# One-hots with the nodes innermost and a slot-major count matrix in a graph network

**Profiler page.** The page is one execution under the profiler, slowest core; times in us unless marked ns, Lnnn a source line. Parts: engine busy times, 40 slices in busy tenths (PEclk is TensorE's granted clock), DMA queues, the critical chain, the costliest instruction groups (busy, mean ns, idle before and its releaser), DMA issues.

```text
span 4459.7 us, 92238 instructions
## 1 busy us (share of the span) xinstructions
PE 3581.7 (80%) x33723; PEld 2952.2 (66%) x33723; DVE 2753.6 (62%) x4359; ACT 699.9 (16%) x1305; POOL 2494.0 (56%) x2285
## 2 busy tenths in 40 slices
PE   5878777588888488888557998985989895779987
PEld 4777776577777377777456887875878785334443
DVE  5777776699999779999855555543555553221112
ACT  1222222000000000000012333331333332000000
POOL 3888887577777577777635555555555555000000
PEclk9888887599999699999768999996999997879979
DMA  2343343132232123232121222222222224744445
GB/s 81 112 121 111 113 117 99 30 78 79 75 81 76 27 74 80 76 81 75 34 63 56 82 81 87 77 74 52 77 86 82 83 84 152 277 182 173 176 162 212
DMA packets 223334, 438.90 MB, mean 98 GB/s; under 512 B 77434, under 2 KB 156990, under 8 KB 223240
## 3 DMA queue, kind: packets, MB, share of 16 engines
q1 hardware_dynamic: 127813, 413.58, 27.0%
q0 software_dynamic: 73152, 21.24, 4.6%
q10 hardware_dynamic: 22275, 2.77, 0.4%
HBM read 302.34 MB, written 134.90 MB: 98 GB/s over the span
## 4 chain that ended last, share of the span: by engine, by line
PE 45%; POOL 22%; issue 14%; DVE 13%; DMA 3%; DVEq 1%; SPq 1%; ACT 1%; POOLq 0%; ACTq 0%
POOL rows L659 19%; PE ps L926 14%; PE ps L1109 10%; PE ps L941 8%; PE ps L981 4%; POOL ends L684 3%; PE ps L971 2%; DVE tmp L1234 2%; DVE msg L1258 2%; PE ps L863 2%; PE ps L920 2%; DVE msg L1265 2%; DVE hot_src L1568 1%; PE ps L1091 1%; DMA rows<-table,slot 1%
## 5 line engine op out<-in xcount | busy, mean ns | idle before, releaser
L659 POOL DMA_INDIRECT rows<-tableR,slot x1156 | 1372.7, 1187 | 837.6 <-DVE slot L1194 359.2
L926 PE MATMUL ps<-x,hot_src 125*128 125x128 bf16 (+1 forms) x17748 | 1485.8, 240 | 0.0
L926 PEld LDWEIGHTS ps<-x,hot_src 125*128 125x128 fp8e4 x17748 | 1339.1, 104 | 36.8
L659 POOL DMA_INDIRECT rows<-table,slot x952 | 910.1, 956 | 363.9 <-issue 299.1
L1210 DVE TENSOR_REDUCE rows<-ps 128x32 f32<-128x288 f32 (+1 forms) x816 | 421.3, 517 | 781.2 <-PE ps L926 768.9
L997 PE MATMUL ps<-wn,attr 97*128 97x256 bf16 x4896 | 619.7, 278 | 174.8 <-DVE prod L1258 153.9
L920 PE MATMUL ps<-away,code 128*128 128x144 bf16 x1972 | 485.3, 246 | 218.0 <-DVE hot_src L1568 132.8
L997 PEld LDWEIGHTS ps<-wn,attr 97*128 97x128 bf16 x4896 | 468.3, 99 | 274.1 <-issue 211.2
L1109 PE MATMUL ps<-wide,xs 125*48 125x480 bf16 (+2 forms) x1500 | 458.1, 465 | 74.9 <-DVEq L1731 74.9
L941 PE MATMUL ps<-tmp 128*128 128x125 bf16 x1440 | 383.6, 401 | 114.0 <-DVE tmp L1234 114.0
L920 PEld LDWEIGHTS ps<-away,code 128*128 128x128 fp8e4 x1972 | 220.7, 112 | 269.4 <-issue 229.7
(11 more groups left out here) (299 smaller groups left out, 3501.3 us busy)
## 6 DMA issues: line engine op xcount, KB each, us to landing
wide<-adj SPq DMA_DIRECT2D x45, 3000.0 KB, 10.3
hot_src<-hots SPq DMA_DIRECT2D x68, 624.0 KB
attr<-hiddens SPq DMA_DIRECT2D x68, 576.0 KB
sums<-flat SPq DMA_DIRECT2D x170, 192.0 KB, 1.9
hot_src<-hots SPq DMA_DIRECT2D x68, 480.0 KB
hots<-hot_src SPq DMA_DIRECT2D x34, 768.0 KB, 3.7
adj<-attr SPq DMA_DIRECT2D x30, 750.0 KB, 3.3
adj<-ends SPq DMA_DIRECT2D x30, 750.0 KB, 3.2
```

The lines of the kernel that those rows point to most:

```text
L659: pool.indirect_dma_start(out=rows[h][:, c, 0:p.width], out_offset=None, in_=p.table[:, :], in_offset=bass.IndirectOffsetOnAxis(ap=slot[h] ...
L926: i = nc.tensor.matmul(o[:, c, :, q0:q0 + qn], hot_src[h][0:PN, at:at + P], x3[:, d, j, :, q0:q0 + qn], start=False, stop=(j == 2 and d == ...
```

**Timings so far.**

- median of three runs: 4468.01 us (4467.26 to 4468.28)
- profiled execution: 4461.45 us, span 4459.7 us
- PE busy: 3581.7 us (80%)
- DVE busy: 2753.6 us (62%)
- POOL busy: 2494.0 us (56%)
- ACT busy: 699.9 us (16%)
- chain that ended last: PE 45%, POOL 22%, issue 14%, DVE 13%
- of it, fills (L941): 8%
- of it, streamed matmuls (L1109): 10%
- of it, item one-hots (L1234): 2%
- `wide<-adj` loads: 45 of 3000.0 KB, 10.3 us to landing

**Reference program.**

```python
row = jnp.concatenate([edge_index[0], loops])
col = jnp.concatenate([edge_index[1], loops])
...
norm = deg_inv_sqrt[row] * deg_inv_sqrt[col]

def gcn_layer(h, W, b):
    h = h @ W
    msg = norm[:, None] * h[row]
    agg = jax.ops.segment_sum(msg, col, num_segments=N)
    return agg + b
h = jax.nn.relu(gcn_layer(x, W1, b1))
h = jax.nn.relu(gcn_layer(h, W2, b2))
return gcn_layer(h, W3, b3)
...
x = _layernorm(x + _L0_gnn_ref(...))   # one matrix per edge type, GRU
x = _layernorm(x + _L1_gnn_ref(...))   # one matrix per edge, GRU, twice
x = _layernorm(x + _L2_gnn_ref(...))   # mean per relation, twice
x = _layernorm(x + _L3_gnn_ref(...))   # three convolutions, above
```

**Modification.** The item one-hots turn from (node, item) to (item, node), so that one item's 128 or 125 values lie in a row; the constant 0 to 127 is no longer repeated 12 times and is broadcast over the items, and the key is broadcast along the innermost axis. A fill's counts go to PSUM, the staging tile, `adj` and the streamed tile as (slot, item, destination) instead of (item, slot, destination). For one slot a group of four blocks then holds four runs of 120 elements, where it held 96 runs of 5. The instructions, their number and the bytes moved stay as they were, and so do the loops and semaphores.

```diff
-        hot_p = [tmp_all[...].bitcast(bf16).rearrange("p (n i) -> p n i", i=SUB)
+        hot_p = [tmp_all[...].bitcast(bf16).rearrange("p (i n) -> p i n", i=SUB)
-        hot_d = [tmp_all[...].bitcast(bf16).rearrange("p (n i) -> p n i", i=SUB)
+        hot_d = [tmp_all[...].bitcast(bf16).rearrange("p (i n) -> p i n", i=SUB)
-        upto = prod[...].rearrange("p a b c -> p (a b c)")[:, 0:P * SUB // 2].bitcast(bf16).rearrange(
-            "p (n i) -> p n i", i=SUB)
+        upto = prod[...].rearrange("p a b c -> p (a b c)")[:, 0:P // 2].bitcast(bf16)
...
-        wide = [sb(f"wide{k}", [P, GC, Q, D], bf16) for k in range(NA)]
+        wide = [sb(f"wide{k}", [P, GB, Q, BI * D], bf16) for k in range(NA)]
...
-        fill_ps = ps[:, 3584:3584 + FILL * PN].rearrange("p (i n) -> p i n", i=FILL)
+        fill_ps = ps[:, 3584:3584 + FILL * PN].rearrange("p (q i d) -> p q i d", q=Q, i=FILL)
...
-                    sp.dma_start(wide[n % NA][:, :, :, :].rearrange("p (b i) q d -> p b (i q d)", b=GB),
+                    sp.dma_start(wide[n % NA][:, :, :, :].rearrange("p b q n -> p b (q n)"),
...
-                    pool.iota(upto, pattern=[[1, P], [0, SUB]], base=0, channel_multiplier=0,
+                    pool.iota(upto, pattern=[[1, P]], base=0, channel_multiplier=0,
...
-                                        staged[h][:, g * FILL * PN:(g + 1) * FILL * PN].rearrange("p (i n) -> p i n", i=FILL),
+                                        staged[h].rearrange("p (q i d) -> p q i d", q=Q, i=BI)[:, :, g * FILL:(g + 1) * FILL, :],
                                         fill_ps, ACT.Copy).then_inc(b_left, 1)
...
-                    m = nc.tensor.matmul(fill_ps[:, i, :], hot_p[k][:, :, i0 + i], hot_d[k][:, :, i0 + i],
+                    m = nc.tensor.matmul(fill_ps[:, :, i, :], hot_p[k][:, i0 + i, :], hot_d[k][:, i0 + i, :],
                                          start=True, stop=True)
...
-                    n = o.shape[1]
-                    i = V.tensor_tensor(o, upto[:, 0:n, :],
-                                        item_keys[:, at, a, k * SUB:(k + 1) * SUB].broadcast_to([P, n, SUB]), ALU.is_equal)
+                    n = o.shape[2]
+                    i = V.tensor_tensor(o, upto[:, 0:n].unsqueeze(1).broadcast_to([P, SUB, n]),
+                                        item_keys[:, at, a, k * SUB:(k + 1) * SUB].rearrange("p b i -> p (b i)").unsqueeze(
+                                            2).broadcast_to([P, SUB, n]), ALU.is_equal)
```

More of the change, by code:

```diff
@@ L249, in build @@
         item_off = lin_all[:, 0:NK * (TAB + F)].rearrange("p (k e) -> p k e", k=NK)[:, :, 0:CE]
-        hot_p = [tmp_all[:, 1518 * k:1518 * k + P * SUB // 2].bitcast(bf16).rearrange("p (n i) -> p n i", i=SUB)
+        hot_p = [tmp_all[:, 1518 * k:1518 * k + P * SUB // 2].bitcast(bf16).rearrange("p (i n) -> p i n", i=SUB)
                  for k in range(2)]
-        hot_d = [tmp_all[:, 1518 * k + P * SUB // 2:1518 * (k + 1)].bitcast(bf16).rearrange("p (n i) -> p n i", i=SUB)
+        hot_d = [tmp_all[:, 1518 * k + P * SUB // 2:1518 * (k + 1)].bitcast(bf16).rearrange("p (i n) -> p i n", i=SUB)
                  for k in range(2)]
-        upto = prod[:, :, :, :].rearrange("p a b c -> p (a b c)")[:, 0:P * SUB // 2].bitcast(bf16).rearrange(
-            "p (n i) -> p n i", i=SUB)
+        upto = prod[:, :, :, :].rearrange("p a b c -> p (a b c)")[:, 0:P // 2].bitcast(bf16)
         staged = [attr2[:, 1, 1024:1024 + Q * D * BI // 2].bitcast(bf16), ends_all[:, 0:Q * D * BI // 2].bitcast(bf16)]
```

**Outcome.** Faster: a run takes 1.0% less time than it did.

The changed kernel takes 4424.39 us (median of 4 runs, 4420.84 to 4434.66) against 4468.15 us: a ratio of 0.990 (95% interval 0.988 to 0.992). It is faster by 44 us, 1.0%, where 182 us were forecast. The profiled execution has a span of 4432.9 us against 4459.7 us.

The account below looks back on a forecast made before the run. The prediction took TensorE to carry the builds' chain and full DMA engines to bound the first and third convolutions. 4468 - 88 (builds) - 94 (convolutions) = 4286 us, range 4205 to 4375 us.

Parts of the forecast that it names:

- the builds: Builds in the last two edge passes: 227 us relieved on TensorE, less 97 and 42 us for one-hots, saves 88 us.
- Fills of contiguous one-hots: Builds, TensorE: with contiguous one-hots a fill of four matmuls takes about 0.28 us, not 0.91; 360 fills save 227 us.
- Slower one-hots: Builds, VectorE: a one-hot takes 1.75 us, not 0.94; two before the first fill add 1.6 us per half-step, 97 us.
- The second pair of one-hots: Builds: the other two one-hots, after the third pick, come out in part, 0.7 us per half-step, 42 us.
- What follows a wait on TensorE: Builds: after two waits instead of one, nine picks at 1.08 us instead of 0.59; only in the slower case.
- its case for a slower kernel: Builds: one-hots' 3.2 us per half-step wholly out, or slow picks; no convolution gain; 60 x 2 us more, 4588 us; chance 0.05.
- Convolutions: The three convolutions: streamed matmuls of 480 columns take 220 ns, not 298; 58 us in the second, 94 us in all.
- the groups fetched ahead: First and third convolutions: DMA engines already full, so only groups loaded in advance gain, some 18 us for each convolution.

**Why the prediction was wrong.**

The forecast was 4286 us, 182 us faster: 88 us from the builds and 94 us from the convolutions. The kernel became 44 us faster, 4424 us. The direction held only because the convolutions gained 105 us; the builds went the other way.

**The main cause.** The new one-hots are slower on VectorE, and the chain pays for that more than the shorter fills give back. A one-hot of 1,536 elements went from 0.94 to 1.74 us, because the key is now an operand that stands still along the innermost axis. TensorE therefore waits longer ahead of the first of six fills in a half-step (5.44 us to that fill from VectorE's message multiply, which comes once per half-step; it was 3.85 us) and for the first time ahead of the fourth (idle 1.14 us). After these waits more of its work runs at the lower clock level than before the change. In all, a half-step went from 20.51 to 21.58 us, 60 of them some 64 us. With the old one-hots and the new matrix order the kernel took 4357.9 us: the new one-hots, with the shorter fills that they bring, cost 66 us.

**Fills of contiguous one-hots (forecast 0.28 us instead of 0.91 us, 227 us in all): right.** A fill takes 0.29 us, 0.072 us per matmul, so TensorE is relieved of 6 x 0.62 = 3.7 us per half-step. The Trainium skill, page "Advanced Engine Details and Errata", section "SBUF Cachelines", says that SBUF has lines of 16 bytes, that a line has to be hit at least twice for full speed, and that another line for each access costs. The trace agrees: at a stride of 24 bytes an operand's element sits in a line of its own, and a matmul took 0.227 us, against 0.072 us with the elements side by side. With the old one-hots and the new order of the counts in PSUM a fill still took 0.91 us, so the gain comes from the operands.

**Slower one-hots (forecast 1.75 us by the histogram's one-hot, 1.6 us per half-step ahead of the first fill): right in both numbers.** A group of the same engine, shape and operand form in another stage, the histogram's 1.75 us, gave the price. With a second row of constants in place of the repeated key the compare took 0.943 us in the same layout, so the repetition along the innermost axis is shown to be the reason. The Trainium skill, page "VectorE: DVE Perf Modes", section "What auto-detection actually checks", says that an operation on two tensors runs at two elements per cycle only if every tensor is 16-bit with a step of plus or minus 1. The trace agrees: the key's step became 0, and the time rose by 0.80 us for 1,536 elements.

**The second pair of one-hots (forecast 0.7 us per half-step): under-sized.** TensorE's wait ahead of the fourth fill measures 1.14 us on average, which is 68 us over 60 half-steps instead of 42 us. In the half-steps with no slow picks it is 1.42 us, 85 us over 60; where four slow groups of picks lie ahead of it, it is about 0.5 us, as slower work fills a part of the wait.

**What follows a wait on TensorE (no term of its own): the step that failed.** The forecast saw that nine picks took 1.08 us after a wait and 0.59 us later, and put it only into its case for a slower kernel, at a chance of 0.05. What that case describes is what the builds did. After the change 135 of 756 pick groups ran at about 1.1 us, before 38 of 793, and the granted clock of 500 us of pass 3 fell from 0.97 to 0.89. 1.08 us for nine matmuls of 144 columns is 120 ns each, 1.2 columns per ns, which is the lower of the two levels, 1.2 GHz; at 0.59 us the matmuls run at the upper one. With spare matmuls on TensorE during the same waits the granted clock was 1.00, and the kernel took 4290 us instead of 4424 us. Half-steps with no slow picks take 20.10 us before the change (39 of 59) and 19.73 us after it (5 of 59), where the means are 20.51 and 21.58 us. So the lower clock cost 0.41 us per half-step before and costs 1.85 us now, 1.44 us more: 60 x 1.44 = 86 us. That is more than half of the 152 us by which the builds missed (forecast 88 us less, measured some 64 us more). With the spare matmuls a half-step takes 19.23 us; that kernel also swaps two semaphore waits ahead of a fill, worth some 0.5 us per half-step, and this fits the 19.73 us.

The rest of the miss, 66 us, stands without the clock: the half-steps with no slow picks became only 0.37 us shorter, 22 us over 60 where 88 us were forecast. Of them the shorter fills give 3.72 us, the first wait takes 1.57 us back and the second 1.42 us, which would leave 0.73 us; the second wait is 0.7 us more than forecast, 43 us over 60, and the other 0.36 us, 22 us over 60, was not assigned.

**Convolutions (forecast 94 us: 58 us in the second, 18 us in each of the others): near in size, but for the first and third not for the reason given.** From the first streamed matmul to the end the time fell by 105 us: 66 us in the second convolution, 12 in the first, 27 in the third. A streamed matmul takes 207 ns, a little less than the 220 ns put in. The Trainium skill, page "TensorE: Matmul & The Clock Gate", section "Back-to-back issue gap", gives N / 2.4 + 2.5 ns for isolated matmuls at the upper clock, an estimate of 202.5 ns for 480 columns, and says that this over-counts where long matmuls follow one another; the 207 ns measured in such a stream lie within 3% of it and show no over-count.

The forecast let only the groups fetched ahead gain in the first and third convolution, because the DMA engines were already full at 372 GB/s and a group would need 8.3 us. But before the change TensorE was busy all the time in both stretches and set the pace itself, 8.4 us per group. Asked for faster, the loads of the first convolution ran at 412 GB/s, some 7.5 us per group, and its streamed matmuls became 26 us shorter, as the third's became 27 us shorter, with some 5 us of waiting for loads left in each. The first handed 14 us back: its chain now runs through the stores of its results, which took 14.6 us to land instead of 9.2 us, and the second convolution started 62.1 us after its last streamed matmul instead of 48.0 us. That 12 and 27 us come near twice 18 us is luck.

**What to carry to other kernels.**

A layout that suits the engine that reads it can cost the engine that writes it: price both, look in the trace for a group with the new operand form on each, and follow the slower writer to the wait that it ends. A wait added on TensorE is not priced by its length alone; if the trace shows the same matmuls slower after a wait, a change that lengthens waits gets a term for that in the sum; here that term was some 86 us, beside 60 x 3.0 = 180 us for the waits themselves. Where two parts of a change can be had one without the other, as the matrix order without the one-hots here, time each by itself: that part alone gave 4358 us.

**What the runs showed of the hardware.**

The DMA engines' share of 1.00 at 372 GB/s was not their ceiling: with the same loads asked for faster, the first convolution ran at 412 GB/s at a share of 1.03. And the loss of clock hung on the waits, not on the shorter work of a half-step: with the short fills and the short waits (idle 1.60 us ahead of the first fill, in the run whose one-hots hold zeros) 16 of 821 pick groups were slow, with the short fills and the long waits (3.17 and 1.14 us) 135 of 756. With the old fills and a wait of 1.93 us, before the change, it was 38 of 793.
